# A matrix scan and a folded tanh layer on eight cores: two pieces turned by DMA, statistics on ScalarE, new orders on every engine

## The edit

The third and fourth piece of the first layer are turned by DMA instead of TensorE and ScalarE. The statistics of the third piece go from VectorE to ScalarE, as those of the fourth were already. GpSimd's loads put w_scan ahead of most of the second piece's x. The second layer's tiles from the ninth on have their normalized copies in places of their own (in `w12`, free by then) with a semaphore each. The last tile's `tanh`, `last_add` and `store` go in halves. The orders of all engines are new.

```diff
         def xn2(n):
-            return xn[:, n % 3, :]
+            return xn[:, n % 3, :] if n < 8 else w12[:, n - 8, :]
 
         def turned2(n):
-            return tr[n % 3], 16 * (n // 3 + 1)
+            return (tr[n % 3], 16 * (n // 3 + 1)) if n < 8 else (tr[n - 5], 16)
...
# SyncE's queue
+            def turn1(q, jt):
+                if q >= 2:
+                    wait_full(e, "m", q - 2, 1, 1)
+                e.wait_ge(xn_ready, 4 * q + jt - 3)
+                e.dma_start_transpose(
+                    out=xnT[:, q % 2, :, 128 * jt:128 * (jt + 1)],
+                    in_=xn1[:, jt, :]).then_inc(tr1[jt], 16)
...
             for jt in range(4):
                 load_first(0, jt)
+            for jt in range(4):
+                turn1(2, jt)
             load_wp()
+            for jt in (0, 1, 2):
+                turn1(3, jt)
             load_second(0)
+            turn1(3, 3)
...
# GpSimd's loads
-            for jt in (0, 1, 2):
+            load_first(1, 0)
+            for i in (0, 2, 1):
+                load_ws(i)
+            for jt in (1, 2, 3):
                 load_first(1, jt)
-            load_ws(0)
-            load_first(1, 3)
-            for i in (1, 3, 2):
-                load_ws(i)
+            load_ws(3)
             load_w1(0)
-            load_w1(1)
             load_w2(0)
             load_first(2)
+            load_w1(1)
             load_w2(1)
+            load_w2(2)
             load_first(3)
             load_w2(3)
-            load_w3(0)
-            load_w2(2)
-            for i in (1, 2, 3):
+            for i in range(4):
                 load_w3(i)
...
# TensorE, the end
-            for jt in (0, 1, 2):
-                ffn(2, jt)
+            ffn(2, 0)
             proj(3, 0)
+            ffn(2, 1)
+            proj(3, 1)
+            ffn(2, 2)
+            proj(3, 2)
             ffn(2, 3)
-            for jt in (1, 2, 3):
-                proj(3, jt)
+            proj(3, 3)
             for jt in range(4):
                 ffn(3, jt)
...
# ScalarE, the middle
-            apply1(2, 0)
+            apply1(2, 3)
             stats_act(3, 1)
-            turned_out(2, 0)
+            fold1_out(2)
+            cast(0)
             stats_act(3, 2)
-            apply1(2, 1)
-            fold1_out(2)
-            apply1(2, 2)
             fold1_out(3)
-            turned_out(2, 1)
...
# VectorE
             def stats_in(q, lo, hi):
-                if q < 3:
+                if q < 2:
...
                 else:
-                    e.wait_ge(mv_ready, 4 * (q - 3) + hi)
+                    e.wait_ge(mv_ready, 4 * (q - 2) + hi)
...
             def last_add(q, jt):
                 n = 4 * q + jt
+                if n == 15:
+                    for c in range(2):
+                        e.wait_ge(half_read, c + 1)
+                        sl = slice(512 * c, 512 * c + 512)
+                        e.scalar_tensor_tensor(xslot(q, jt)[:, sl], xslot(q, jt)[:, sl], br[:, n:n + 1],
+                                               bt[:, n % NBT, sl], OP.add, OP.add).then_inc(y_ready, 1)
+                    return
```

More of the change, by code:

```diff
@@ L154, in build_nc @@
         turned = sem("tile_turned")
+        tr1 = [sem(f"turned_first{jt}") for jt in range(4)]
         x_in = [[sem(f"x_in{q}_{jt}") for jt in range(4)] for q in range(2)]
@@ L173, in build_nc @@
         v2_ready = sem("v2_ready")
-        tr = [sem(f"transposed{i}") for i in range(3)]
+        tr = [sem(f"transposed{i}") for i in range(11)]
         y_ready = sem("y_ready")
+        half_full, half_read = sem("half_full"), sem("half_read")
         y_out = [sem(f"y_out{q}") for q in range(NQ)]
@@ L255, in store @@
             def store(q, jt):
+                if q == 3 and jt == 3:
+                    for c in range(2):
+                        e.wait_ge(y_ready, 16 + c)
+                        sl = slice(512 * c, 512 * c + 512)
+                        e.dma_start(out=y_v[q, :, jt // 2, jt % 2, sl],
+                                    in_=xslot(q, jt)[:, sl]).then_inc(y_out[q], 16)
+                    return
                 e.wait_ge(y_ready, 4 * q + jt + 1)
@@ L274, in sync_program @@
             store(0, 1)
+            store(0, 2)
             turn(1, 3)
-            store(0, 2)
+            store(0, 3)
             turn(2, 0)
-            store(0, 3)
             store(1, 0)
             turn(2, 1)
+            turn(2, 2)
             store(1, 1)
-            turn(2, 2)
+            turn(2, 3)
             store(1, 2)
-            turn(2, 3)
             store(1, 3)
[L286 to L290, removed]
+            store(2, 0)
+            store(2, 1)
+            turn(3, 0)
+            store(2, 2)
+            turn(3, 1)
+            store(2, 3)
+            turn(3, 2)
+            store(3, 0)
+            turn(3, 3)
+            for jt in (1, 2, 3):
                 store(3, jt)
             for q in range(NQ):
-                e.wait_ge(y_out[q], 64)
+                e.wait_ge(y_out[q], 80 if q == 3 else 64)
         def pool_program(e):
@@ L347, in pool_program @@
             e.wait_ge(x_in[0][0], 16)
-            for jt in (0, 1, 2):
+            load_first(1, 0)
+            for i in (0, 2, 1):
+                load_ws(i)
+            for jt in (1, 2, 3):
                 load_first(1, jt)
-            load_ws(0)
-            load_first(1, 3)
-            for i in (1, 3, 2):
-                load_ws(i)
+            load_ws(3)
             load_w1(0)
-            load_w1(1)
             load_w2(0)
             load_first(2)
+            load_w1(1)
             load_w2(1)
+            load_w2(2)
             load_first(3)
             load_w2(3)
-            load_w3(0)
-            load_w2(2)
-            for i in (1, 2, 3):
+            for i in range(4):
                 load_w3(i)
-            for n in range(6):
+            for n in (0, 1, 2):
                 rstd2(n)
             load_last()
-            for n in range(6, 16):
+            for n in range(3, 16):
                 rstd2(n)
@@ L396, in scan_in @@
                     e.wait_ge(ws_in[job], 16)
-                if job == 0:
+                if job == 0 and q >= 2:
+                    for jt in range(4):
+                        e.wait_ge(tr1[jt], 16 * (q - 1))
+                elif job == 0:
                     wait_read(e, "t", q, 0)
@@ L468, in ffn @@
                                       start=False, stop=(g == 7))
+                    if n == 15 and c == 0:
+                        mm.then_inc(half_full, 1)
                 mm.then_inc(sem_full("f", q, jt), 1)
@@ L475, in tensor_program @@
             scan_in(0, 0, 1)
-            turn(1, 0)
-            turn(1, 1)
             scan_in(0, 1, 0)
             scan_in(0, 1, 1)
-            turn(1, 2)
-            turn(1, 3)
+            for jt in range(4):
+                turn(1, jt)
             scan_in(1, 0, 0)
@@ L487, in tensor_program @@
             scan_in(1, 1, 1)
[L488 to L494, removed]
+            for eb in range(2, 6):
+                fold1(eb)
+            scan_in(2, 0, 0)
+            scan_in(2, 0, 1)
             fold1(6)
-            turn(2, 3)
+            scan_in(2, 1, 0)
             fold1(7)
[L498 to L503, removed]
             scan_in(2, 1, 1)
-            turn(3, 3)
             fold2(0)
+            scan_in(3, 0, 0)
             fold2(1)
-            scan_in(3, 0, 0)
+            scan_in(3, 0, 1)
             fold2(2)
-            scan_in(3, 0, 1)
+            scan_in(3, 1, 0)
             fold2(3)
-            scan_in(3, 1, 0)
+            scan_in(3, 1, 1)
             proj(0, 0)
-            scan_in(3, 1, 1)
+            fold2(4)
             proj(0, 1)
-            fold2(4)
+            fold2(5)
             proj(0, 2)
-            fold2(5)
+            fold2(6)
             proj(0, 3)
-            fold2(6)
+            fold2(7)
             proj(1, 0)
-            fold2(7)
             proj(1, 1)
@@ L569, in apply1 @@
                 e.wait_ge(ln_ready, n + 1)
-                if q >= 1:
+                if q > 2:
+                    e.wait_ge(tr1[jt], 16 * (q - 2))
+                elif q >= 1:
                     e.wait_ge(turned, n - 3)
@@ L641, in moments @@
                 step(e.activation(nm[:, n:n + 1], xsum[:, n:n + 1], AF.Copy, scale=-1.0 / D))
-                if n >= 3:
+                if n == 8:
+                    wait_full(e, "f2", 7)
+                elif 3 <= n < 8:
                     e.wait_ge(*turned2(n - 3))
@@ L658, in tanh @@
                 n = 4 * q + jt
+                if n == 15:
+                    e.wait_ge(y_ready, n - NBT + 1)
+                    for c in range(2):
+                        if c:
+                            wait_full(e, "f", q, jt)
+                        else:
+                            e.wait_ge(half_full, 1)
+                        sl = slice(512 * c, 512 * c + 512)
+                        e.activation(bt[:, n % NBT, sl], pair("f", q, jt)[:, sl],
```

(282 more changed lines are left out.)

6 lines of the change are left out of this document (4 added, 2 removed), and 23 rows, old and new, of the table order.

## The computation

```python
# x: (8, 2048, 1024) float32; one sequence per core
u = layernorm(x)                       # first layer
xn = rms_norm(u)
M = (xn @ W_m.T).reshape(B, T, 256, 2, 2)
M = M / max(sqrt(sum(M*M)), 1e-6)      # each 2x2 matrix
S[:, t] = M[:, t] @ M[:, t-1] @ ... @ M[:, 0]     # prefix product over time
h = (S @ v_vec).reshape(B, T, 512)
x = x + u + out_scale * (h @ W_proj.T)
# second layer
x = x + tanh(layernorm(x) @ weight @ aux_weight1 @ aux_weight2 + bias)
```

## Where the time went without the edit

| | |
|---|---|
| time, 3 runs | 261.86 us (261.51 to 262.55) |
| profiled execution | 262.84 us |
| span of the slowest core | 261.3 us (cores 255.2 to 261.3) |
| TensorE busy | 219.3 us (84%), 1056 matmuls |
| VectorE busy | 200.0 us (77%) |
| ScalarE busy | 173.6 us (66%) |
| GpSimd busy | 34.9 us (13%) |
| chain that ended last | PE 71%, DMA 14%, ACT 8% |

### One profiled run, no edit

The page is one execution under the profiler, slowest core; times in us unless marked ns, Lnnn a source line. Parts: engine busy times, 40 slices in busy tenths (PEclk is TensorE's granted clock), DMA queues, the critical chain, the costliest instruction groups (busy, mean ns, idle before and its releaser), DMA issues.

```text
span 261.3 us, 3633 instructions; the slowest of 8 cores (255.2 to 261.3 us)
## 1 busy us (share of the span) xinstructions
PE 219.3 (84%) x1056; PEld 100.7 (39%) x1056; DVE 200.0 (77%) x330; ACT 173.6 (66%) x249; POOL 34.9 (13%) x61
## 2 busy tenths in 40 slices
PE   0024769599999399999999999999999999996891
PEld 0023234334444144544444444444444444442340
DVE  0389727589997899879999998889999899661131
ACT  0265567834679999999864888778567664379221
POOL 2542000200100000000000311243421110013000
PEclk9999997979999889999999999999999999999799
DMA  5999999999883119509436095324966652632623
GB/s 71 271 227 164 148 168 173 171 320 242 226 161 58 24 48 341 97 11 333 101 93 271 0 323 96 67 43 140 328 188 197 155 151 92 242 107 53 162 83 161
DMA packets 30490, 41.19 MB, mean 158 GB/s; under 512 B 22403, under 2 KB 22403, under 8 KB 30086
## 3 DMA queue, kind: packets, MB, share of 16 engines
q1 hardware_dynamic: 26000, 24.13, 32.5%
q0 software_dynamic: 4176, 16.78, 30.5%
q10 hardware_dynamic: 294, 0.05, 0.1%
HBM read 35.70 MB, written 8.39 MB: 169 GB/s over the span
## 4 chain that ended last, share of the span: by engine, by line
PE 71%; DMA 14%; ACT 8%; issue 3%; POOL 2%; DVE 1%; ACTq 0%; DVEq 0%; SPq 0%; POOLq 0%
PE ps L465 21%; PE ps L402 20%; PE ps L430 11%; DMA ws<-w_scan 9%; PE ps L445 9%; PE ps L416 7%; DMA xs<-x 3%; PE ps L460 2%; ACT xn L584 1%; PE ps L388 1%; ACT xn L582 1%; DMA xnT<-xn 1%; ACT xn L644 1%; POOL xs L321 1%; ACT bt L662 1%
## 5 line engine op out<-in xcount | busy, mean ns | idle before, releaser
L402 PE MATMUL ps<-xnT,ws 128*128 128x512 bf16 x256 | 62.5, 402 | 8.1 <-ACT xnT L592 4.4
L465 PE MATMUL ps<-w,xnT 128*128 128x512 bf16 x256 | 59.5, 387 | 3.7 <-DMA xnT<-xn 3.7
L402 PEld LDWEIGHTS ps<-xnT,ws 128*128 128x128 bf16 x256 | 25.8, 102 | 41.4 <-issue 15.9
L465 PEld LDWEIGHTS ps<-w,xnT 128*128 128x128 bf16 x256 | 25.3, 99 | 35.7 <-issue 6.8
L388 PE MATMUL ps<-ident_sb,xn 128*128 128x128 bf16 x128 | 11.0, 241 | 24.4 <-ACT xn L572 22.4
L416 PE MATMUL ps<-w,w 128*128 128x512 bf16 x128 | 30.2, 393 | 0.3 <-ACT w L630 0.3
L445 PE MATMUL ps<-wpb,hT 128*128 128x512 bf16 x128 | 29.9, 379 | 0.0
L430 PE MATMUL ps<-w,w 128*128 128x512 bf16 x128 | 28.8, 379 | 0.0
L662 ACT ACTIVATE bt<-ps 128x1024 f32<-128x1024 f32 x16 | 16.2, 1014 | 17.2 <-PE ps L465 17.2
L604 ACT ACTIVATE ab<-ps 128x1024 f32<-128x1024 f32 x16 | 16.4, 1022 | 15.0 <-PE ps L402 15.0
L340 POOL TENSOR_SCALAR ve<-ss 128x1 f32<-128x1 f32 x16 | 6.9, 431 | 110.2 <-ACT xn L644 110.2
(11 more groups left out here) (86 smaller groups left out, 310.1 us busy)
## 6 DMA issues: line engine op xcount, KB each, us to landing
w<-w_ffn POOLq DMA_DIRECT2D x8, 512.0 KB, 8.6
xs<-x POOLq DMA_DIRECT2D x2, 2048.0 KB, 29.8
xs<-x SPq DMA_DIRECT2D x2, 2048.0 KB, 9.4
y<-xs SPq DMA_DIRECT2D x8, 512.0 KB, 3.4
xs<-x SPq DMA_DIRECT2D x4, 512.0 KB, 10.0
xs<-x POOLq DMA_DIRECT2D x4, 512.0 KB, 9.7
ws<-w_scan POOLq DMA_DIRECT2D x4, 512.0 KB, 20.5
w<-w_ffn1t POOLq DMA_DIRECT2D x2, 1024.0 KB, 33.0
```

The costliest lines, as they stand in the source:

```text
L402: mm = e.matmul(pair("m", q, h, ep)[:, 512 * e2:512 * (e2 + 1)], ws[:, job, e2, g, :], xnT[:, q % 2, g, :], start=(g == 0), stop=(g == 7))
L465: mm = e.matmul(pair("f", q, jt)[:, 512 * c:512 * (c + 1)], xnT[:, q % 2, g, 128 * jt:128 * (jt + 1)], w123[:, g, 512 * c:512 * (c + 1)], ...
```

## Measured

Slower: a run takes 1.4% more time than it did.

The changed kernel takes 265.98 us (265.33 to 268.46), the kernel before, in runs beside it, 261.69 us (260.86 to 262.55): 1.0136 times the time, 95% interval 1.0094 to 1.0178. It is slower by 1.4%, and the interval excludes 1. Runs in which one die was over 1% slower than the other, at a lower clock, are kept out of every ratio: one of four of the changed kernel (268.46 us), two of four with both edits together, which so has no interval, two of four with the old end, and one of thirteen of the kernel before.

The account below looks back on a forecast made before the run. TensorE was taken to bound the middle and end, but VectorE's last scan to limit the gain: scan end 214.5, plus 34 and 4.4, gives 253 us; 4 to 5 us off for earlier scans, so 248.5 us, range 242.5 to 256.

Parts of the forecast that it names:

- The last scan at 214.5 us, less 4 to 5: VectorE's last scan, ending at 222.4 us before, ends at about 214.5, and 4 to 5 us sooner by starting earlier.
- The statistics that leave VectorE: Eight statistics, 66.34 to about 71.2 us on VectorE, leave it and bring the last scan some 5 us earlier.
- The earlier start: Scans start earlier because weights are loaded ahead of the second x: put at 4 to 5 us.
- The two last additions put behind it: On VectorE, two last additions of 1.28 us move behind the last scan, which so comes earlier.
- Behind it 34 us, and an end of 4.4: After the last scan: four projections and seven products, 4 x 1.73 + 7 x 3.88 = 34 us, then 4.4 us.
- The last tile in halves: At the kernel's end, halving the last tile takes off about 1.2 us.
- Up to 13.3 + 1.9 us: At TensorE's end, 229.3 to 242.6 us, projections between third-piece products hide the waiting chain: up to 13.3 + 1.9 us.
- In the middle little changes: Mid-kernel TensorE waits up to 3.95 us for ScalarE, which gains 11.6 us of statistics and gives up eight 1.0 us copies.
- The prediction's way to a slower time: Late loads hold third-piece statistics and turnings; ScalarE delays second-layer folds and second scan 15 us more: 264 us; slower 0.09.
- The turnings that leave TensorE: Eight turnings of the third and fourth piece leave TensorE, 0.45 us each: 3.6 us.

Follow-up runs that it names:

- both edits together: Changed kernel with the fourth piece's last turning DMA issued ahead of the 2 MB load and the eighth first fold ahead of the preceding product: 260.31 and 261.00 us.
- the old end: Changed kernel with all engines' last-piece orders as before, projections behind the third piece's third product; own places and halves stay: 267.79 and 271.38 us, 1.0278 times before.
- the new end: Last piece's projections between the third piece's products, other engines' orders to suit; put alone into the kernel before: 265.09 us, 1.0144 times before.

## Review

### Why the prediction was wrong

The prediction was 248.5 us, faster; the change is slower, 265.98 against 261.69 us.

**The main cause of the loss: the move of the turnings to a DMA queue was counted as a gain alone.** The prediction took 3.6 us off TensorE for the turnings that go to DMA, and put the wait for those DMAs at nothing. In SyncE's queue the last turning DMA of the fourth piece stands behind a 2 MB load that nobody needs yet. It landed 12.67 us after its issue. The fourth piece's first product waited for it, at a lower clock afterwards, and VectorE, whose order has the norms of the fourth piece's 2x2 matrices within the third scan, stood for 6.54 us. With the turning put ahead of the load, and nothing else, the kernel took 262.88 us against 262.43, 1.001 times (0.9986 to 1.0034), where the change as made is 1.0136 times. That is 3 of the 17 us between forecast and measurement: it makes the change slower instead of the same. That it is not faster lies in the forecast's sum.

**"The last scan at 214.5 us, less 4 to 5": this step carried the forecast, and it failed.** By it the last scan ends at about 210 us; on the slowest core it ended at 222.0, where the kernel before has 222.4. The statistics that leave VectorE were worth their 5 us: from the last step of the first piece's normalization, shown below, to the first scan's final addition VectorE needs 36.3 us instead of 41.0 (medians of the cores). The earlier start, 4 to 5 us in the forecast, was not there: that step begins 0.4 us earlier in the median (50.2, 50.6), and 1.8 us on the slowest cores, before and after:

```profile
53.00 2.29 DVE L888 SCALAR_TENSOR_TENSOR ab<-sq,ab 128x2048 f32<-128x2048 f32 x1 [1.55 <-ACT sq L615]
```

```profile
51.21 2.29 DVE L922 SCALAR_TENSOR_TENSOR ab<-sq,ab 128x2048 f32<-128x2048 f32 x1 [0.84 <-ACT sq L639]
```

So the change was 4.8 us ahead after the second scan (124.4, 129.2), and not 9 to 10. The third scan then lost 3.9 of them to the wait above, so that the last one's final addition began at 218.0 instead of 219.0 us. With the turning ahead of the load it began at 214.6; with the eighth of the first folds earlier as well, so that the third weight came sooner, at 212.8. The two last additions put behind it were sized rightly: in that last run it is 87.3 us from the second scan's final addition to the last one's, in the kernel before 89.8.

**"Behind it 34 us, and an end of 4.4": 3.5 us short.** From the start of the final addition to the end the changed kernel needs 43.1 us; the prediction's terms and the addition's own 1.2 us give 39.6. What it left out is the cast of the scan's state on ScalarE, which the first projection waits for as well. On the slowest core, ScalarE's timeline:

```profile
221.33 0.30 ACT L677 ACTIVATE nb<-nm,r 128x1 f32<-128x1 f32 x1 [2.86 <-POOL r L371]
221.72 1.24 ACT L679 ACTIVATE w<-xthird,nb,r 128x1024 bf16<-128x1024 f32 x1
222.87 1.00 ACT L700 ACTIVATE bt<-ps 128x1024 f32<-128x1024 f32 x1
223.77 1.04 ACT L648 ACTIVATE hT<-S 128x1020 bf16<-128x1020 f32 x1
224.72 0.20 ACT L649 ACTIVATE hT<-S 128x4 bf16<-128x4 f32 x1
```

The addition ends at 222.0, the cast at 224.9, the projection starts at 225.17. TensorE was itself busy until 225.07, so in the changed kernel the last scan and TensorE's own work bound the end together. The kernel before also measures 39.6 us from the final addition, by accident the same number: it has its waits there, but fewer products stand behind the scan. So the new end is no gain by itself: put alone into the kernel before, it took 265.09 us, 1.0144 times (1.0084 to 1.0203), with TensorE waiting 5.0 us for the cast. It suits a kernel whose TensorE is the late one: the changed kernel with the old end took 267.79 and 271.38 us, 1.0278 times before (1.0184 to 1.0372). The last tile in halves was sized rightly: from the last product to the end of the span it is 4.5 us instead of 5.6.

The last scan's end 12 us later than forecast, 3.5 us more behind it, and 1.6 us that lie outside the span, which the forecast left out, are the 17 us between 248.5 and the 265.47 of the profiled execution.

**"Up to 13.3 + 1.9 us" at the end: wrong as well, though the forecast did not go by it.** It took the time between two products in the chain of waits, 229.3 to 242.6 us, for idle time of TensorE. The chain passes over other engines there, but TensorE worked meanwhile. Its own timeline, of the kernel before, shows it:

```profile
229.12 5.34 PE L445 MATMUL ps<-wpb,hT 128*128 128x512 bf16 x24
...
236.25 3.61 PE L465 MATMUL ps<-w,xnT 128*128 128x512 bf16 x16 [1.35 <-DMA xnT<-xn]
...
242.64 5.30 PE L465 MATMUL ps<-w,xnT 128*128 128x512 bf16 x16 [2.35 <-DMA xnT<-xn]
```

Three projections and a whole product stand in that gap. The waits are 1.35 + 2.35 = 3.7 us, not 13.3.

**"In the middle little changes": wrong, but not through the engine that was feared.** The prediction's way to a slower time was ScalarE, late by its statistics. ScalarE normalized the last tile of the fourth piece at 112.28 us, not later than before (113.41). That tile's turning was late by the queue behind it. The time of that story, 264 us, was near by accident.

**The turnings that leave TensorE** were forecast at 3.6 us, and no run shows them alone. On the slowest cores TensorE was 2.6 us behind the kernel before at the end of the second piece's products and 4.1 us ahead at the end of the third's. Of these 6.6 us the seven turnings that stood between, at 0.45 us each, are 3.1; shorter waits are 2.0, and a fold at the full clock (3.62 instead of 5.07 us) is 1.5. Then TensorE stood for 4.64 us at once, because the eighth first fold now comes later and the last quarter of the third weight is loaded over what that fold reads. To end that wait alone brought nothing: with that fold 3.45 us earlier and the queue left as it is, the kernel took 267.89 us, and the wait for the turning grew to 7.74 us. With both repaired the kernel took 260.31 and 261.00 us against 262.43 (260.92 to 263.24), too few runs to show a gain; what the earlier scan gives, 6.2 us, goes for the most part behind the last scan (44.0 instead of 39.6 us).

### What to carry to other kernels

When work moves to a DMA queue, look at what stands ahead of it in that queue, above all large loads that nobody needs soon: a 3.5 us transfer became one of 12.67. A gap between two pieces of one engine in the chain of waits is not that engine's idle time; read its own timeline before a stall is priced. And here an order that puts more work behind a slower engine's last step gained only where that step was not waited for: measure from it to the end, before and after.

### What the runs showed of the hardware

In the changed kernel a turning DMA issued behind a 2 MB load on SyncE's queue landed after 12.67 us, against a median of 3.5, and its issuing instruction lasted 6.24 us against 1.26. The wait for it, 2.04 to 4.18 us on the eight cores, came shortly after another of 3.87 to 4.64 us, and the 16 products behind it took 4.91 to 6.52 us instead of 3.62 on seven cores and 3.61 on the eighth. With the turning ahead of the load the same products took 3.62 us on the slowest core. Of the two waits one hid the other wholly: shortening the first by 2.9 us lengthened the second by 4.7, some 2 us of it because the turning landed later. In the kernel before with the new end, a wait of 5.01 us was followed by 8 matmuls in 3.57 us that take 1.89 elsewhere.
